# A two-layer transformer kernel: projections directly after the scores, transposes of four units in one run

**Profile.** How to read it: one execution, slowest core, us unless ns; L and a number is a source line. 1 busy time by engine, 2 the same in 40 slices (tenths; PEclk the granted TensorE clock), 3 DMA queues, 4 the chain that set the end, 5 groups by cost and what they waited for, 6 DMA issues and landing times.

```text
span 675.8 us, 15656 instructions
## 1 busy us (share of the span) xinstructions
PE 629.4 (93%) x4449; PEld 482.9 (71%) x4449; DVE 413.4 (61%) x1066; ACT 448.7 (66%) x1451; POOL 357.1 (53%) x470
## 2 busy tenths in 40 slices
PE   4999999989999999987669999999999999998976
PEld 3777677778767777776657777677787767776965
DVE  5566666635766666636636666666357666665355
ACT  3778778754787878734337878778357787877243
POOL 4365665671466566543514665665525666565321
PEclk9999999999999999999889999999999999999988
DMA  7011111131111111121001111112211111111001
GB/s 249 16 49 31 31 33 44 31 96 31 32 33 44 34 31 32 49 93 64 2 19 32 32 47 31 31 34 66 58 48 33 31 31 45 34 31 32 2 0 32
DMA packets 44316, 28.61 MB, mean 42 GB/s; under 512 B 2608, under 2 KB 42544, under 8 KB 44272
## 3 DMA queue, kind: packets, MB, share of 16 engines
q1 hardware_dynamic: 43008, 27.27, 13.5%
q10 hardware_dynamic: 1184, 0.41, 0.2%
q0 software_dynamic: 80, 0.39, 0.2%
HBM read 10.76 MB, written 0.52 MB: 17 GB/s over the span
## 4 chain that ended last, share of the span: by engine, by line
PE 85%; DVE 7%; issue 4%; ACT 3%; DMA 1%; DVEq 0%; ACTq 0%
PE work L501 18%; PE score L474 18%; PE work L486 17%; PE score L602 8%; PE work L402 7%; PE work L404 6%; PE work L403 6%; PE score L663 3%; ACT probs L733 2%; DVE newton L871 1%; DVE rstd L863 1%; PE score L410 1%; DVE heads_t L1018 1%; DVE x_sb L906 1%; DVE stats L846 1%
## 5 line engine op out<-in xcount | busy, mean ns | idle before, releaser
L354 POOL TENSOR_TENSOR probs<-probs,inv_sum 128x512 f32<-128x512 f32 x256 | 261.2, 1041 | 191.4 <-DVE inv_sum L937 191.4
L733 ACT ACTIVATE probs<-score,neg_max 128x256 f32<-128x256 f32 x512 | 235.8, 476 | 64.2 <-DVE neg_max L925 64.2
L925 DVE TENSOR_REDUCE neg_max<-score 128x2 f32<-128x512 f32 x256 | 164.8, 684 | 50.1 <-PE score L474 50.1
L501 PE MATMUL work<-probs_t,v_pair 128*64 128x256 f32 x1024 | 137.0, 389 | 6.5
L486 PE MATMUL work<-ident,probs 128*128 128x128 f32 x1024 | 137.0, 276 | 3.2 <-ACT probs_t L740 1.8
L486 PEld LDWEIGHTS work<-ident,probs 128*128 128x128 f32 x1024 | 114.3, 140 | 32.4 <-POOL probs L354 18.6
L474 PE MATMUL score<-keys,queries 64*128 64x256 f32 x1024 | 127.8, 389 | 0.0
L931 DVE COPY probs_t<-work 128x512 f32<-128x512 f32 x128 | 88.5, 691 | 48.6 <-PE work L486 47.9
L474 PEld LDWEIGHTS score<-keys,queries 64*128 64x128 f32 x1024 | 93.6, 186 | 32.2 <-issue 22.2
L740 ACT ACTIVATE probs_t<-work 128x512 f32<-128x512 f32 x128 | 77.3, 604 | 58.1 <-PE work L486 58.1
L501 PEld LDWEIGHTS work<-probs_t,v_pair 128*64 128x64 f32 x1024 | 67.5, 136 | 57.5 <-issue 41.2
(11 more groups left out here) (86 smaller groups left out, 614.2 us busy)
## 6 DMA issues: line engine op xcount, KB each, us to landing
v_pair<-v_sb SPq DMA_DIRECT2D x64, 256.0 KB, 2.7
wq_raw<-in_wq_dram SPq DMA_DIRECT2D x4, 512.0 KB, 5.2
wo_sb<-in_wo_dram SPq DMA_DIRECT2D x4, 512.0 KB, 3.8
wv_raw<-in_wv_self_dram SPq DMA_DIRECT2D x2, 512.0 KB, 5.8
wk_raw<-in_wk_self_dram SPq DMA_DIRECT2D x2, 512.0 KB, 7.5
w_up_raw<-in_w_up_dram SPq DMA_DIRECT2D x2, 512.0 KB, 8.0
wv_raw<-in_wv_cross_dram SPq DMA_DIRECT2D x2, 384.0 KB, 4.7
wk_raw<-in_wk_cross_dram SPq DMA_DIRECT2D x2, 384.0 KB, 6.0
```

What stands on the lines that cost most here:

```text
L354: pool.tensor_tensor(probs[:, u], probs[:, u], inv_sum[:, u, :, None].broadcast_to([P, seq_tiles, seq]), ALU.mult).then_inc(normed, 1)
L501: m = nc.tensor.matmul(pv_bank(b)[head, 0:seq], v_pair[:, b * seq_tiles + kt, head], probs_t[:, (2 * b + hh) % 4, kt, :], start=(kt == 0), ...
L733: m = nc.scalar.activation(probs[:, u, s, :], score_bank[u % 4][:, s * seq:(s + 1) * seq], ACT.Exp, bias=neg_max[:, u, s:s + 1], accum_out ...
L925: nc.vector.tensor_reduce(neg_max[:, u, :], score_bank[u % 4][:].rearrange("p (s k) -> p s k", k=seq), AX.X, ALU.max, negate=True).then_in ...
```

**Old kernel.**

| what | value |
|---|---|
| time, median of 3 runs | 677.88 us (677.66 to 678.94) |
| profiled execution, its own time | 677.56 us |
| its span in the trace | 675.8 us |
| TensorE busy | 629.4 us, 93% |
| VectorE busy | 413.4 us, 61% |
| ScalarE busy | 448.7 us, 66% |
| GpSimd busy | 357.1 us, 53% |
| chain that ended last: TensorE's share | 85% |
| mean granted TensorE clock | 0.987 |
| one half pair in the loop, 122.08 to 129.49 us | 7.41 us, TensorE busy 7.29, VectorE 4.93, ScalarE 5.88, GpSimd 5.16, clock 1.00 |

**Computes.**

```python
h = _layernorm(x, g1, b1)
q = (h @ wq).reshape(B, Sq, 16, 64)
k = (cond @ wk).reshape(B, Sk, 16, 64)     # cond is h itself in self-attention
v = (cond @ wv).reshape(B, Sk, 16, 64)
attn = softmax(einsum('bqhd,bkhd->bhqk', q, k) * 64 ** -0.5)
out = einsum('bhqk,bkhd->bqhd', attn, v).reshape(B, Sq, 1024)
x = out @ wo + bo + x
```

**Modification.** In both halves of `pair_body`, TensorE issues the projections directly after the scores and then the transposes of all four units; before, they stood between the second and the third unit (in the second half) or in the same place of the first half. ScalarE copies the queries ahead of the first odd turned unit. VectorE copies the keys ahead of the last row maxima of the half, and the first even turned unit after those maxima and one inversion. No instruction is added or left out; buffers and semaphores are the same.

```diff
@@ TensorE, pair_body
                 score(n, 1, has_prev)
                 if has_prev:
+                    next_projections(L, kind, n, 0, n * batches - 3)
                     turn(n - 1, 4)
                     turn(n - 1, 5)
-
-                    next_projections(L, kind, n, 0, n * batches - 3)
                     turn(n - 1, 6)
                     turn(n - 1, 7)
...
-                turn(n, 0)
-                if not has_prev:
-                    pe.wait_ge(*v_out_by(att_n(L, kind), 12))
-                turn(n, 1)
                 if not has_prev:
                     pe.wait_ge(*v_out_by(att_n(L, kind), 13))
                     pe.wait_ge(*v_out_by(att_n(L, kind), 14))
                 if has_next:
                     next_projections(L, kind, n, 1, n * batches - 1 if has_prev else None)
+                turn(n, 0)
+                if not has_prev:
+                    pe.wait_ge(*v_out_by(att_n(L, kind), 12))
+                turn(n, 1)
                 turn(n, 2)
                 turn(n, 3)
@@ ScalarE, pair_body
                     exponentials(n, 1)
+                    queries_out(n, 1, proj_bank(0))
                     turned_out(n - 1, 5)
-                    queries_out(n, 1, proj_bank(0))
                     turned_out(n - 1, 7)
...
                 exponentials(n, 5)
-                turned_out(n, 1)
                 if has_next:
                     queries_out(n, 2, proj_bank(0))
+                turned_out(n, 1)
                 turned_out(n, 3)
@@ VectorE, pair_body
                     maxima(n, 1)
-                    turned_out(n - 1, 4)
                     maxima(n, 2)
+                    keys_out(n, 1, proj_bank(1))
                     maxima(n, 3)
                     invert(n, 0)
+                    turned_out(n - 1, 4)
                     invert(n, 1)
                     turned_out(n - 1, 6)
-                    keys_out(n, 1, proj_bank(1))
                     invert(n, 2)
...
                 maxima(n, 5)
-                turned_out(n, 0)
                 maxima(n, 6)
+                if has_next:
+                    keys_out(n, 2, proj_bank(1))
                 maxima(n, 7)
                 invert(n, 4)
+                turned_out(n, 0)
                 invert(n, 5)
                 turned_out(n, 2)
-                if has_next:
-                    keys_out(n, 2, proj_bank(1))
                 invert(n, 6)
```

**Estimate beforehand.** The prediction took TensorE as the loop's bound: 56 stops of 1.4 us make 78 us, four last half pairs about 4, sum 82, so 760 us, 8 times in 10 between 744 and 776.

**Outcome.**

| | before | after |
|---|---|---|
| time, median (lowest to highest) | 678.21 us (677.66 to 678.94) | 741.75 us (741.06 to 741.81) |
| span of the profiled execution | 675.8 us | 739.9 us |
| TensorE busy | 629.4 us, 93% | 633.3 us, 86% |
| VectorE busy | 413.4 us | 412.7 us |
| chain that ended last: TensorE, VectorE | 85%, 7% | 72%, 17% |

A forecast was written before the change was run, and what follows sets the result against it.

The forecast's parts named there:

- The direction: Whole kernel: slower, at a chance of 0.96; faster 0.02, within 0.2% 0.02.
- its mechanism: Transposes of the third unit: TensorE waits for VectorE's copy of the first from the same bank, from 126.41 to 127.8 us.
- The size of the stop: Before the third unit's transposes: TensorE stands 1.4 us in each of 56 half pairs with projections, 78 us.
- nothing after it gives this back: Weighing after the stop: it followed at once before too, but for a 0.12 us gap, so nothing was taken off.
- The case named for the other side: Loop: VectorE keeps up with four units and the weighing's 0.12 us gap goes 56 times, giving 671 us; faster 0.02.
- The last half pair of each attention: No projections there, but the copy falls behind two more maxima and an inversion: about 1 us each, 4 in all.
- the prediction's two terms: Stops in 56 half pairs, 78 us, and the last half pairs of four attentions, 4 us: sum 82 us.

**Why the prediction was wrong.**

The direction and its mechanism held; the size was too large, 760 us with a range of 744 to 776, where 741.75 was measured. One term, the gain at the weighing, was put at nothing and was worth 17 to 19 us.

**The main cause of the measured outcome, as forecast.** The third transposed unit of a half pair waits for VectorE to copy the first one out of the same bank. Before, the projections between the second and the third unit covered that copy; after, they stand ahead of all four units, and on VectorE the copy stands behind the keys' copy, a maximum and an inversion. TensorE waits 70.7 us in 60 places that cost it 1.4 us in all before. With that copy alone moved ahead of the keys' copy, the kernel took 697.57 us, 20.2 above the kernel before and not 63.5: about 43 us of the loss is the copy's place on VectorE. The new order on TensorE is what makes a late copy costly: with it alone, VectorE and ScalarE in their old order, the kernel took 739.93 us, and there TensorE waited 20.9 us for the copy of the first unit and 33.0 for the keys, copied last.

**The size of the stop.** The forecast was that TensorE stands idle for 1.4 us in each of 56 half pairs, 78 us. The wait measures 1.17 us in the half pair read, and the eight transposes behind it take 1.09 us where they took 0.87 in the stream: 1.39 together. The mechanism held, but that the term fits so closely is luck. The idle time was forecast 0.22 us too long: from the scores' end the first two units took 2.48 us and not 2.40, and TensorE went on after 3.65 us and not 3.79. The 0.22 us of the slower transposes, which the forecast did not have, made up for it.

**The step that failed: "nothing after it gives this back".** The prediction said that the weighing of the values had followed at once before too, but for a gap of 0.12 us, and took nothing off for it. In fact the second half of the weighing waited in the kernel before for the keys, which VectorE copied last, until 128.17 us in the half pair read; the matmuls went on at 128.41. Around that stop the weighing took 2.21 us in place of 1.88. The change copies the keys earlier and so gives back 0.33 us in 56 half pairs, 18.5 us. The run that shows it moved only the keys' copy ahead of the second turned unit in the kernel before: 660.73 us for 677.40, a gain of 16.7 us. That rules out that the weighing is shorter merely because TensorE now waits ahead of it. Taken from the forecast of 760, those 16.7 us leave 743.3, and the 2.5 us by which the last half pairs were forecast too dear, told below, leave 740.8.

**The case named for the other side.** The prediction's way to a faster kernel, 671 us, had VectorE keep up with four units in one run and the 0.12 gap dropped 56 times. VectorE does not keep up even when its copy begins as soon as the first unit is turned: in the kernel of 697.57 us, 0.37 us of waiting are left each time. The gap did go, and it was worth 0.33, nearly three times its visible length.

**The last half pair of each attention.** Forecast at about 1 us each, 4 in all. From its scores to the output projection it took 7.91 us before (136.92 to 144.83) and 8.28 after (151.84 to 160.12), and the same to 0.01 us in the other three attentions, so 0.37 each, 1.5 in all. TensorE waited there for copies before too, 0.7 us against 1.4 after, and ScalarE's exponentials end this stretch in both.

**The sum again.** In the half pair read, 1.17 of waiting, 0.22 at the transposes behind it and 0.08 more where the projections rather than the transposes now start behind the scores make 1.47 us; less 0.33 for the weighing, 1.14. Over all 56 the mean grows from 7.43 to 8.53 us, so by 1.10, 61.6 us in all. With 1.5 for the last half pairs that is 63.1, against 63.5 measured. The loss without what is given back shows between two kernels: the changed one lies 63.5 above the kernel before, and the one with the keys alone moved lies 16.7 below it, 80.2 us together, where the prediction's two terms make 82.

**What to carry to other kernels.**

When work that covered a copy is moved away on one engine, ask of the engine that copies where the copy now stands and what it waits for first; here moving one copy ahead of three other operations was worth 43 us without any change on TensorE. A reorder that moves one copy later and another earlier can lose and gain at once: take off what the earlier one frees. Here it could have been found at a short piece called issue inside a run of matmuls, with a wait in TensorE's program at the same place. The parts are best tried apart: here one small part of the slower change, taken alone, made the kernel 2.5% faster.

**What the hardware showed that was not expected.**

A short stop in this stream of matmuls cost more than the gap that the chain of waits shows; the ends of matmuls are modelled in the profile, so the time from start to start is the safer reading. Sixteen matmuls of the weighing take 1.88 us in one run; with a 0.12 us stop after the eighth they take 1.01 + 0.12 + 1.08 = 2.21 us. The Trainium skill says in "TensorE: Matmul & The Clock Gate", section "Step-by-step: what each phase is for", that a matmul in a stream hides its drain under the next one and a lone one can't. The trace agrees in kind, though no run here shows that the drain is the cause. Behind the wait for VectorE eight transposes take 0.22 us more (1.09 for 0.87). Where the projections follow the scores without a visible gap, the first matmul takes 0.20 us more (0.43 for 0.23).

A wait can be missing from the list of waits. The kernel before had none for the keys and called its gap issue. With TensorE's order alone changed, the keys came later still, and the same place was listed 56 times with 33.0 us. In that kernel as in the one before TensorE goes on 0.24 us after the end of the keys' copy (128.17 to 128.41, and 133.13 to 133.37).
